# Five routing groups instead of four, ScalarE normalising the rows, and two weight tiles asked for ahead of the first rows

**Profile.** How to read it: one execution, slowest core, us unless ns; L and a number is a source line. 1 busy time by engine, 2 the same in 40 slices (tenths; PEclk the granted TensorE clock), 3 DMA queues, 4 the chain that set the end, 5 groups by cost and what they waited for, 6 DMA issues and landing times. The chain is left out here.

```text
span 626.1 us, 12072 instructions
## 1 busy us (share of the span) xinstructions
PE 485.1 (77%) x3962; PEld 429.6 (69%) x3963; DVE 371.4 (59%) x910; ACT 245.5 (39%) x550; POOL 240.9 (38%) x272
## 2 busy tenths in 40 slices
PE   1668999999999999999830007999999999999000
PEld 0558778778777778787620007999999999998000
DVE  6554677778777877778463003565555555555095
ACT  3453555565555655565100003333333333332037
POOL 5527970005006800581068710433344333443160
PEclk9977999999999999999875557999999999999655
DMA  8902650000001100010013108878888888782273
GB/s 290 339 1 106 234 200 1 1 3 1 1 2 40 32 1 2 32 40 2 2 52 90 54 24 303 263 267 282 279 265 262 270 281 274 261 261 94 62 231 117
DMA packets 49764, 83.28 MB, mean 133 GB/s; under 512 B 5392, under 2 KB 34576, under 8 KB 44592
## 3 DMA queue, kind: packets, MB, share of 16 engines
q1 hardware_dynamic: 43152, 69.99, 33.8%
q0 software_dynamic: 4656, 9.75, 4.4%
q10 hardware_dynamic: 1904, 2.89, 1.3%
HBM read 61.29 MB, written 21.31 MB: 132 GB/s over the span
## 5 line engine op out<-in xcount | busy, mean ns | idle before, releaser
L1540 POOL DMA_INDIRECT made_rows<-yt,to_i x80 | 76.7, 958 | 142.7 <-DVE yt L1514 130.5
L426 POOL DMA_INDIRECT expert_rows<-y_sb,slot_i x64 | 68.4, 1069 | 126.6 <-DVE slot_i L344 107.5
L1496 DVE TENSOR_TENSOR hT<-pU,sg 128x512 f32<-128x512 f32 x80 | 55.3, 691 | 73.9 <-PE pU L1416 73.0
L1466 ACT ACTIVATE sg<-pG 128x512 f32<-128x512 f32 x80 | 47.8, 598 | 120.2 <-PE pG L1416 90.8
L1433 PE MATMUL pD<-w_sb,hT 128*128 x640 | 78.1, 275 | 0.9 <-DVE hT L1496 0.9
L1433 PEld LDWEIGHTS pD<-w_sb,hT 128*128 128x128 f32 x640 | 74.6, 192 | 1.1 <-issue 1.1
L1031 DVE TENSOR_TENSOR am<-pAT,causal 128x768 f32<-128x768 f32 x64 | 60.7, 949 | 20.2 <-PE pAT L614 20.2
L634 PE MATMUL pO<-am,vs 128*64 128x256 f32 (+1 forms) x512 | 55.7, 339 | 2.4 <-DVE am L1031 2.4
L1407 PE MATMUL pX<-ident,xt 128*128 128x128 f32 x80 | 15.8, 280 | 44.9 <-DMA xt<-expert_rows 44.9
L1414 PE MATMUL pG<-x_hi,wt 128*128 128x256 f32 x160 | 49.1, 307 | 0.0
L613 PE MATMUL pAT<-qd,kd 64*128 64x256 f32 x256 | 45.6, 430 | 2.8 <-DVE am L1031 1.7
(11 more groups left out here) (231 smaller groups left out, 1258.7 us busy)
## 6 DMA issues: line engine op xcount, KB each, us to landing
wt<-expert_parts SPq DMA_DIRECT2D x40, 1024.0 KB
xt<-expert_rows SPq DMA_DIRECT2D x40, 133.0 KB, 2.3
expert_parts<-high SPq DMA_DIRECT2D x16, 256.0 KB, 2.6
expert_parts<-w_lo SPq DMA_DIRECT2D x16, 256.0 KB, 2.4
made<-made_rows SPq DMA_DIRECT2D x16, 256.0 KB, 4.4
x_sb<-in_L_attn_x SPq DMA_DIRECT2D x4, 512.0 KB, 8.9
w_lo<-in_L_ffn_W ACTq DMA_DIRECT2D x1, 2048.0 KB, 14.5
w_lo<-in_L_ffn_W SPq DMA_DIRECT2D x1, 2048.0 KB, 11.1
```

The source lines that it names most:

```text
L426: nc.gpsimd.indirect_dma_start(out=rows_d[:, :], out_offset=bass.IndirectOffsetOnAxis(ap=slot_i[:, k, t:t + 1], axis=0), in_=y_sb[:, t, LO ...
L1466: nc.scalar.activation(sg[:, a], pG[a][:], ACT.Silu).then_inc(t_silu, 1)
L1496: nc.vector.tensor_tensor(hT[:, r % 2, 2 * a:2 * a + 2, :], pU[a][:], sg[:, a], ALU.mult).then_inc(t_hid, 1)
L1540: nc.gpsimd.indirect_dma_start(out=made_d[:, :], out_offset=bass.IndirectOffsetOnAxis(ap=to_i[:, r, n:n + 1], axis=0), in_=yt[:, r, n, :], ...
```

**Old kernel.**

- time, median of 3 runs: 627.12 us (625.13 to 629.38)
- the profiled execution's own time: 627.94 us
- its span in the profile: 626.1 us
- mean granted TensorE clock: 0.897
- busy: PE / DVE / ACT / POOL: 485.1 / 371.4 / 245.5 / 240.9 us

**Computes.**

```python
xn = layernorm(x) * gamma + beta
q, k, v = heads(xn @ Wq), heads(xn @ Wk), heads(xn @ Wv)     # 8 heads of 64
alpha = sigmoid(heads(xn @ Wa + ba));  k = k / max(norm(k), 1e-12)
S = alpha_t * S + outer(k_t, v_t);  o_t = S.T @ q_t          # scan over 256 steps
x = layernorm(2 * x + o @ Wo)                                # the "rows" x1
logits = x @ Wr.T;  probs = softmax(logits)
w, idx = top_k(probs, 2);  w = w / w.sum()
y = sum_e combine[:, e] * ((silu(x @ W1[e]) * (x @ W3[e])) @ W2[e])
out = layernorm(x + y)
```

**Change tried.** The tiles are routed in five groups of 8, 8, 8, 4 and 4. The first two are spread over four steps as before. Groups 3 and 4 are routed in two steps each (12 and 13, 14 and 15), and the last, of four tiles, behind the last step. ScalarE writes the normalised rows with a scale and a shift, where GpSimd did. The row weights count on a semaphore of their own. In the expert block SyncE asks for the weights of slots 0 and 1 first, then waits for the sent rows, then asks for the rows. The rest of the diff cuts buffers to the size of the group.

```diff
     TG = 8
-    NG = NTILES // TG
-    RPG = TG // TPB
-    ROUTE = 31
+    GROUPS = [(0, 8), (8, 8), (16, 8), (24, 4), (28, 4)]
+    NG = len(GROUPS)
+    ROUTE = 28
...
+        shift = sb("shift", [P, NTILES])
...
         def group(q):
-            n = q % NG
-            return slice(n * TG, (n + 1) * TG)
+            start, n = GROUPS[q % NG]
+            return slice(start, start + n)
+
+        def size(q):
+            return GROUPS[q % NG][1]
+
+        def tiles_before(q):
+
+            return q // NG * NTILES + GROUPS[q % NG][0]
...
         def row_logits(dve, q):
-            tl = group(q)
+            tl, n = group(q), size(q)
             routed(dve, q, 8)
-            nc.vector.tensor_tensor(lg[:], lg[:], y_sb[:, tl, 0:LOG], ALU.add).then_inc(m_route, 1)
+            nc.vector.tensor_tensor(lg[:, 0:n], lg[:, 0:n], y_sb[:, tl, 0:LOG], ALU.add).then_inc(m_route, 1)
+            dve.wait_ge(m_rs, 2 * (q + 1))
+            nc.vector.scalar_tensor_tensor(shift[:, tl], mean[:, tl], -1.0, rs[:, tl], ALU.mult, ALU.mult).then_inc(m_route, 1)
             routed(dve, q, 9)
-            dve.wait_ge(m_rs, 2 * (q + 1))
-            nc.vector.tensor_tensor(lg[:], lg[:], over(rs[:, tl]), ALU.mult).then_inc(m_route, 1)
-            routed(dve, q, 10)
-            nc.vector.tensor_reduce(top[:, 0], lg[:], AXIS.X, ALU.max).then_inc(m_route, 1)
+            nc.vector.tensor_tensor(lg[:, 0:n], lg[:, 0:n], over(rs[:, tl]), ALU.mult).then_inc(m_route, 1)
+            routed(dve, q, 11)
+            nc.vector.tensor_reduce(top[:, 0, 0:n], lg[:, 0:n], AXIS.X, ALU.max).then_inc(m_route, 1)
...
+            nc.vector.tensor_scalar(part1[:, 0:n], gap[:, 0:n], 1.0, None, ALU.add).then_inc(m_weights, 1)
...
         def row_gap(act, q):
-            act.wait_ge(m_route, ROUTE * q + 19)
-            nc.scalar.activation(gap[:], gap[:], ACT.Exp).then_inc(m_gap, 1)
+            act.wait_ge(m_route, ROUTE * q + 20)
+            nc.scalar.activation(gap[:, 0:size(q)], gap[:, 0:size(q)], ACT.Exp).then_inc(m_gap, 1)
+
+        def write_x1(act, q, a, b):
+
+            act.wait_ge(m_route, ROUTE * q + 10)
+            for t in range(group(q).start + a, group(q).start + b):
+                nc.scalar.activation(y_sb[:, t, LOG:WIDE], y_sb[:, t, LOG:WIDE], ACT.Identity,
+                                     scale=rs[:, t:t + 1], bias=shift[:, t:t + 1]).then_inc(m_x1, 1)
...
-        def write_x1(pool, q):
-            tl = group(q)
-            pool.wait_ge(m_rs, 2 * (q + 1))
-            pool.wait_ge(m_route, ROUTE * q + 4)
-            for t in range(tl.start, tl.stop):
-                nc.gpsimd.tensor_scalar(y_sb[:, t, LOG:WIDE], y_sb[:, t, LOG:WIDE], mean[:, t:t + 1], rs[:, t:t + 1],
-                                        ALU.subtract, ALU.mult).then_inc(m_x1, 1)
-
         def send_rows(pool, q):
             tl = group(q)
-            pool.wait_ge(m_x1, TG * (q + 1))
+            pool.wait_ge(m_x1, tiles_before(q) + size(q))
+            pool.wait_ge(m_weights, 4 * (q + 1))
             pool.wait_ge(m_route, ROUTE * (q + 1))
             pool.sem_inc(s_turn, 1)
             for t in range(tl.start, tl.stop):
...
-
-                if i < RPG:
-                    return None, 0
-                return i // RPG - 1, i % RPG
+            def at(i, spread, dense):
+
+                if 4 <= i < 12:
+                    return i // 4 - 1 if i % 4 == spread else None
+                if 12 <= i < 16:
+                    return i // 2 - 4 if i % 2 == dense else None
+                return None
+
+            def done_at(i, spread, dense, step, *more):
+
+                q = at(i, spread, dense)
+                if q is not None:
+                    step(*more[:1], q, *more[1:])
...
                     copy_out(i, 2)
+                    done_at(i, 0, 0, row_deviations, act)
                     if has_second(i):
                         gate_exps(i + 2)
+                    done_at(i, 2, 1, row_gap, act)
                     copy_out(i, 3)
                     if has_second(i):
                     if has_second(i):
                         gate_logs(i + 2)
-                    if q is not None and ph == 0:
-                        row_deviations(act, q)
-                    if q is not None and ph == 2:
-                        row_gap(act, q)
+                    if at(i, 2, None) is not None:
+                        write_x1(act, at(i, 2, None), 0, 4)
+                    if at(i, 3, 1) is not None:
+                        write_x1(act, at(i, 3, 1), 4 if i < 12 else 0, size(at(i, 3, 1)))
 
                 rows(step)
                 row_deviations(act, NG - 1)
+                write_x1(act, NG - 1, 0, size(NG - 1))
                 row_gap(act, NG - 1)
...
                 def step(i, p):
                     more = not is_last(i)
-                    q, ph = phase(i)
                     if i > 0:
                         residual(i - 1)
+                    done_at(i, None, 1, second_top, dve)
                     mask(i, 0)
                     if more:
                         scan(i + 1)
...
                         centre(i + 1)
                     if i > 0:
                         row_stats(i - 1)
-                    if q is not None and ph == 0:
-                        join_rows(dve, q)
-                    if q is not None and ph == 1:
-                        row_logits(dve, q)
-                    if q is not None and ph == 2:
-                        second_choice(dve, q)
-                    if q is not None and ph == 3:
-                        row_weights(dve, q)
+                    done_at(i, 0, 0, join_rows, dve)
+                    done_at(i, 1, None, row_logits, dve)
+                    done_at(i, 2, 1, second_choice, dve)
+                    done_at(i, 3, None, row_weights, dve)
                     mask(i, 2)
                     if more:
                         decay_k(i + 1, 1 - p)
-                    if q is not None and ph == 0:
-                        row_variance(dve, q)
-                    if q is not None and ph == 1:
-                        first_choice(dve, q)
-                    if q is not None and ph == 2:
-                        one_hots(dve, q)
+                    done_at(i, 0, 0, row_variance, dve)
+                    done_at(i, 1, None, first_choice, dve)
+                    done_at(i, 2, 1, one_hots, dve)
                     if more:
                         clamp_norms(i + 1)
-                    if q is not None and ph == 3:
-                        row_slots(dve, q, pR)
+                    if at(i, 3, 1) is not None:
+                        row_slots(dve, at(i, 3, 1), pR)
                     mask(i, 3)
                     if more:
                         scale_v(i + 1, 1 - p)
-                    if q is not None and ph == 1:
-                        second_top(dve, q)
-                    if q is not None and ph == 3:
-                        row_slots_f(dve, q)
+                    done_at(i, 1, None, second_top, dve)
+                    done_at(i, None, 0, row_logits, dve)
+                    done_at(i, 3, 1, row_slots_f, dve)
                     if has_second(i):
                         cap(i + 2)
                     if more:
                         decay_q(i + 1, 1 - p)
-                    if q is not None and ph == 3:
-                        row_slots_i(dve, q)
+                    done_at(i, None, 0, first_choice, dve)
+                    done_at(i, None, 1, row_weights, dve)
+                    done_at(i, 3, 1, row_slots_i, dve)
...
             @block.sync
             def _(sp):
                 sp.wait_ge(m_table, TABLE)
-                sp.wait_ge(s_sent, 16 * TOPK * NTILES)
-                sp.wait_ge(s_pads, 16 * E)
                 sp.wait_ge(s_parts, 16 * 2 * E)
                 for i in range(2):
                     sp.wait_ge(s_high_sent[i], 16 * E)
 
-                def step(j, r, turn):
+                def rows_of(j, r):
                     row = sp.value_load(row_i[0:1, bass.ds(j, 1)], min_val=0, max_val=NROWS - SLOT)
                     at_least(sp, t_y, 2 * (j - 3))
                     sp.dma_start(xt[:, r], rows_d[bass.ds(row, SLOT), :].rearrange("(n p) c -> p n c", p=P)).then_inc(t_load[r], 16)
+
+                def weights_of(j, r):
                     e = sp.value_load(expert_i[0:1, bass.ds(j, 1)], min_val=0, max_val=E - 1)
                     at_least(sp, t_up, 2 * (j - 3))
                     sp.dma_start(wt[:, r:r + 1].bitcast(F32), parts_d[bass.ds(e, 1)].rearrange("a p k f -> p a k f")).then_inc(t_weights[r], 16)
+
+                def step(j, r, turn):
+                    if isinstance(j, int) and j < 2:
+                        if j == 0:
+                            weights_of(0, 0)
+                            weights_of(1, 1)
+                            sp.wait_ge(s_sent, 16 * TOPK * NTILES)
+                            sp.wait_ge(s_pads, 16 * E)
+                        rows_of(j, r)
+                    else:
```

(127 more changed lines are left out.)

20 lines of the change are left out of this document (8 added, 12 removed).

**Outcome.** The kernel now needs 2.8% less time.

The changed kernel takes 609.95 us (median of 4, 609.26 to 611.4) beside 628.25 us for the kernel before on the same chip: ratio 0.9717, 95% interval 0.9688 to 0.9747, or 18.3 us less. The profiled execution took 609.49 us, its span is 607.4 us (before 626.1), its mean granted clock 0.909.

What follows compares the result with a forecast made beforehand. GpSimd's queue of row sends was taken to bound the kernel between its two matmul stages. The terms, 627.1 - 27 + 1 + 1, gave 602 us; the forecast was 601.5 us, range 596 to 608.

Steps and rivals of the forecast that it cites:

- its two losses: Against the gain: about 1 us for the first gate matmul coming later, and perhaps 1 us for denser routing and earlier normalisations.
- denser routing: In rows 12 to 15, more routing, with normalisations ahead of the next row's squares, costs perhaps 1 us.
- The weights ahead of the rows: Before the expert slots, two weight tiles ahead of the first rows in the DMA queue delay the first gate matmul about 1 us.
- The end of the block: Between the matmul stages, the first expert tile was asked for at 373.85, 11.2 us behind the last send.
- The last send: On GpSimd between the matmul stages, the sends end at about 335.7 instead of 362.6 us: -27 us.
- TensorE's clock restarted at 0.5: At TensorE's restart after the pause, the clock should begin at 0.5 as before.
- VectorE's table and flag: Between the matmul stages they end at about 335 us too, so nothing more can come from there.
- The third group's sends: Routed two rows earlier, their 20 us on GpSimd go under TensorE's work on rows 14 and 15.
- The one strong way to the other side: Routing and normalisations hold TensorE up over 7 us in each of rows 12 to 15: about 630 us; slower 0.02.

**Why the prediction had the cause right and the size too large.**

**The main cause.** The change makes the kernel 18.3 us faster (609.95 us beside 628.25, ratio 0.9717, 0.9688 to 0.9747) because one group's sixteen sends, some 20 us of GpSimd's queue, leave the pause between attention and experts. That is shown: with the grouping alone put back to four groups the kernel took 628.54 us, nothing faster than before (ratio 1.0, 0.9972 to 1.0029), and with the normalising alone put back on GpSimd 610.39 us, as fast as the whole change. The prediction named this mechanism and counted 27 us for it, 25 with its two losses taken off. The terms add up to 602.1 us, and it gave 601.5 without saying why. The measured time lies 8.5 us above that, outside the range of 596 to 608: about 0.6 us are that step down, 1.1 that the kernel before took 628.25 us this time and not 627.1, and 6.7 that the gain was 18.3 us and not 25.

**The step that failed** is the list of what stands against the gain: "the first gate matmul ... then comes about 1 us later", and 1 us for denser routing, as the only prices. By the profiles 25 us were expected and 18.7 came. The missing 6.3 us are 2.1, 2.3, 1.3 and 0.6 in the four points below:

- *The weights ahead of the rows*, counted 1 us, cost 3.1. The prediction said that the first gate matmul waited for weights already. In the trace of the kernel before it did not: TensorE transposes the rows of slots 0 and 1 ahead of that matmul, and what it stood for, 3.50 us, were the rows of slot 1, which had been asked for behind one weight tile; the gate matmul followed at once. While it stood, the rows of slot 0 were already transposed, copied and split on three engines. In the changed kernel slot 0's rows too come behind both weight tiles, and 2.0 us of that work follow their arrival: from SyncE's first ask to the first gate matmul 10.07 us pass instead of 6.94. In two kernels with moved code that differ in the order of asks alone it was 11.01 us with the weights first and 6.96 with the rows first, and 605.64 and 603.72 us of time, a difference within their spread. The Trainium skill, DMA: Bandwidth & Descriptors, section "Queues, rings and completion order", says that an engine of the DMA consumes one queue's descriptors in ring order. The trace agrees: rows asked for behind two weight tiles came 5.7 us after the ask, rows in front of them 2.3 to 2.4.
- *The end of the block*, carried over as a fixed 11.2 us behind the end of the last send, grew by 2.3. What ends the block is GpSimd's DRAIN, which waits for the last send to land: it ended 2.7 us behind the landing in the five kernels whose last send took 3.7 to 5.8 us to land, and 6.4 us behind the send's start in the kernel before and with four groups, where it took 2.3 and 2.5. In the changed kernel it took 5.8 us, and the block ended 8.5 us behind its start. The last of SyncE's stores of empty rows was issued at the same time (337.05 and 337.00); in the kernel before the late sends of the third group had kept the last send 25 us away from it. That the stores delay the landing is likely and not shown alone: with the stores split over two queues the landing took 4.1 us and the block ended 6.8 us behind the send, yet that kernel took 611.65 us.
- *The last send* ended at 337.96 us, where the terms gave 335.7, or 336.7 with the 1 us for denser routing. 1.3 us are the clock of one execution: in the profiled one the granted clock fell to 0.5 at 313.0 us, under the last step's matmuls. From the first residual (VectorE's addition that closes an attention step) to the last the steps took 241.9 us there, but 239.3 to 239.9 in the five other kernels with five groups; from the first residual to the start of the last send it was 259.9 us beside 258.6 to 258.7 in three of those. The other 1.0 us beyond 335.7 has a cause that the prediction did not name: ScalarE normalises the fourth group only behind its last copy of the step. The group's sends were put at 314.8 us; they began at 317.22, and without the clock's fall still 239.6 us behind the first residual instead of 237.8, and the last eight sends queue right behind them.
- *Code of VectorE*, not counted at all. In the first step of the slot loop's second pass VectorE stood 2.1 us with nothing to wait for, and TensorE waited 1.9 us for it. With 60 instructions that never run put ahead of the loop, the stop was gone (gate matmuls over 194.0 us instead of 195.3) and the kernel took 605.64 us, partly for other reasons. The Trainium skill, Runtime: NRT & Kernel Launch, section "Instruction fetch mechanics", says that code comes in blocks of 256 instructions, of which most engines hold two, and that a taken branch to a block not held stalls until it is fetched. The traces agree: one pass of the loop is 327 instructions of VectorE, and in the 10 us behind the jump back the changed kernel has three packets of instruction DMA, the shifted one none. At the jump itself the changed kernel shows another 2.7 us of idle time, where the shifted one shows 0.85. TensorE's shorter ramp gave back part: 2.7 us at half clock behind the first gate matmul beside 3.8 before; in the other kernels it was 3.0 to 5.3, so this varies. Gate matmuls over 195.3 us instead of 193.6, and 1.1 us less behind the last of them, leave the 0.6.

Denser routing did take the 1 us that was priced: the two steps in which it came first took 16.16 and 16.74 us from one residual to the next, where the kernel before took 15.97 twice. The sum of the steps does not show it, as in the following step of the kernel before the granted clock stood at its lower level for 3.4 us, from 299.2.

**What held.** TensorE's clock restarted at 0.5 as said. VectorE's table and flag ended at 336.2, next to the last send at 338.0, as said. The third group's sends ended at 311.1, under the attention. The one strong way to the other side, denser routing that holds TensorE up by 7 us a step, did not come.

**What to carry to other kernels.**

When a queue is the only thing left in a pause, moving half of it out pays its length until the next engine's end, and what was spaced out by the old queue can now fall together: price the landings and the end of the block anew, and look which engine's DRAIN ends last. Asking early for the large load cost 3 to 4 us here, because a small one needed first had to queue behind it. Read from the wait just ahead of an instruction, and not from the program's outline, what it waits for. Adding or removing code can move a loop to a place where it stalls, so compare stops with no releaser before and after, look for instruction DMA beside them, and test by moving the code with instructions that never run.

**What was not expected of the hardware.**

- Where the slot loop's code lay decided 1.9 us of TensorE's time, though nothing more was executed: VectorE's idle time of 2.07 us (in four kernels out of four with this code of VectorE) was gone in both with the loop moved by 60 instructions.
- A send of 128 rows (66.5 KB) landed 2.3 us after its issue on a quiet queue, and 5.8 us after it beside stores of 133 KB.
- GpSimd's DRAIN at the end of the block ended 2.7 us behind the landing of its last send where that took 3.7 to 5.8 us, and 6.4 us behind the send's start where it took 2.3 or 2.5.
- The granted clock fell to 0.5 late in the last attention step in one of the profiles of six kernels with five groups; the step's last matmuls then took 4.00 us, where the kernel before took 2.12 at full clock. The two kernels with four groups had a fall of 3.4 us instead, at 299.2 and 299.8 us. In a third place, with the order of asks put back, it was 0.57 over the 4 us right behind VectorE's stop, during which TensorE had been busy 2.04 of 4 us; with the empty rows stored by two queues TensorE was busy 1.91 of 4 us there and the clock stayed. Such falls may be behind the spread of one kernel's times (603.17 to 611.61 with the order of asks put back), which was not tested.
